# Tables of the pooled stage rebuilt from a word part, small products and transposes moved, in an eight-core language-model kernel

## The chip, the cores and the metric

The kernel runs on the 8 cores of one Trainium2 chip, every core on its own 4 of 32 sequences, with no exchange between them. The metric is the device time of one execution in microseconds, which is that of the slowest core.

## What is computed

Tokens (32 sequences of 256, ids 0 to 63) go through three layers:

```python
# layer 1, the "tower": chunks of C = 8 tokens, D = 128
h     = emb[chunks] + pos
local = h + mlp2(ln(h), lw1, lb1, lw2, lb2)            # gelu inside
summ  = local.mean(axis=2) @ pool_w + pool_b           # one vector a chunk
for _ in range(3):                                     # messages among 5 neighbouring chunks
    agg  = mean over 5 lags of mlp2([hmsg, nbr], msg_*)
    hmsg = ln(hmsg + mlp2([hmsg, agg], upd_*))
logits = ln(local + hmsg @ bc_w + bc_b) @ head_w       # h: (32, 256, 64)
h = h + attention(layernorm(h))                        # linear attention, 8 heads, chunks of 128
h = h + shared_expert(layernorm(h)) + top-2 of 8 experts
```

## The kernel before

Every engine's program is written out by hand in the order in which it runs, and semaphores join them. There is no scheduler: what stands first in an engine's list runs first.

**The tower as tables.** With 64 words and 8 places there are only 512 different rows `h`. A core holds them as 4 tables of 128 rows (`htab`, rows on partitions). `local` and its pooled image are computed once for the 512 rows, and tokens pick rows of them by products with a 0/1 matrix (`onehot`). The path to the first summary `hT` is:

1. SyncE (SP) queues the loads: `words_sb`, `sm` (identity, biases), `tw` columns 0 to 640 (`ld_mlp`), `ids_sb` (two), the rest of `tw` (`ld_tow`), `cst` (`ld_cst`). After the first `pool_mm` it queues the weights of the later layers.
2. VectorE (DVE) adds `htab`, takes its statistics, GpSimd (POOL) takes the root (`rstd_t`), and DVE writes the normalized `xt`.
3. TensorE (PE) meanwhile transposes `htab` (4 products with the identity), which DVE copies to `hcols`; the same products stay in PSUM as the start of `local`. `keep_warm` is a row of products of zeros that nothing reads.
4. PE transposes `xt`; ScalarE (ACT) scales it to `lnT`; PE folds `lw2` with `pool_w` into `w2p`, then multiplies `lnT` by `lw1` (`mlp1`); ACT takes the gelu into `g1`.
5. PE adds, per table, `hcols` x `pool_w` and `g1` x `w2p` in PSUM (`pool_mm`).
6. ACT writes that as f16 `top_p`, DVE writes what f16 left over as `table_p`, and PE multiplies both by `onehot` (`summ`). ACT makes `hT` (`h_ready`). Between 5 and 6 PE has five small products for later (`small_mm`), three of whose results ACT copies ahead of `hT`.

**The rounds** (`ROUNDS` = 3). Each goes `hT`, PE, ACT `a_sb`, DVE `pre`, ACT gelu, PE (`t_u`), DVE `upre`, ACT `gu`, PE (`t_r`), ACT `square`, POOL `rstd_u`, DVE `rtok`, PE transpose, ACT `hT`. In round 0 PE also computes the two halves of `local` (`local_layer`), which ACT copies out.

**Attention and experts** go in two halves of the tokens. In the first half (h = 0) PE computes queries, keys and values, scores (`b_scores`), the state (`b_state`), outputs (`b_outputs`), and `b_project`; DVE and POOL mask the scores. The transposes of the second half (`a_transposes(1)`) stand behind `b_state(0)`. After the outputs of half 0, ACT copies them in two pieces (`b_output_copies`, `o32`), PE projects, DVE adds the residual (`h_res`, L1205), takes the statistics, POOL the root, DVE writes `xn2`, PE transposes it (`c_transposes(0)`, L638), and the experts start with `l1(0, 0)`.

Of the kernel before, what the change touches and what calls it, by code (L numbers as in the profile page):

```python
# [24 lines left out]
P = 128  # L25
# [24 lines left out]
def position(t):  # L50
# [21 lines left out]
T_L1, T_PW, T_L2T, T_L2, T_MA, T_MB, T_M2T, T_UA, T_UB, T_U2T, T_BCT, T_HW, T_END = (  # L72
    0, 256, 384, 640, 896, 1024, 1152, 1280, 1408, 1536, 1664, 1792, 1856)
# [28 lines left out]
def build(nc, ids, words, small, consts, towerw, attnw, w1, w2, out):  # L102
    with ExitStack() as ctx:
# [45 lines left out]
        hcols = sb("hcols", [P, 4, P])  # L149
# [5 lines left out]
        top_p = sb("top_p", [P, POS // 2, DT], F16)  # L155
        table_p = sb("table_p", [P, POS // 2, DT], F16)
# [205 lines left out]
        def _(pe):  # L362
# [11 lines left out]
            pe.wait_ge(s("ld_small"), 16)  # L374
            pe.wait_ge(s("htab_ready"), 2)
            for k in range(4):
                i = mm(PS[:, local_bank(k // 2), k % 2 * P:(k % 2 + 1) * P], htab[:, k, :], ident, start=k % 2 == 0, stop=False)
                if k % 2 == 1:
                    i.then_inc(s("hcol_mm"), 1)
            keep_warm(6, 4, 512, True)  # L380

            for k2 in range(2):
# [3 lines left out]
                keep_warm(6, 2, 256, True)  # L386
# [4 lines left out]
            mm(PS[:, B_FOLD, 256:257], tw[:, T_PW:T_PW + P], tb[:, B_L2:B_L2 + 1]).then_inc(s("w2p_mm"), 1)  # L391
            for k in range(2):
# [4 lines left out]
                if k == 1:  # L397
                    pe.wait_ge(s("w2p_ready"), 2)
                pe.wait_ge(s("hcols_ready"), k + 1)
                for c in (2 * k, 2 * k + 1):  # L400
                    mm(PS[:, pool_bank(k), c % 2 * P:(c % 2 + 1) * P], hcols[:, c, :], tw[:, T_PW:T_PW + P],
                       start=c % 2 == 0, stop=False)
            for k2 in range(2):
                for f in range(2):
                    pe.wait_ge(s("g1_ready"), 2 * k2 + f + 1)
                    for k in (2 * k2, 2 * k2 + 1):
                        i = mm(PS[:, pool_bank(k2), k % 2 * P:(k % 2 + 1) * P], g1[:, f, k * P:(k + 1) * P], w2p[:, f, :],
                               start=False, stop=f == 1)
                i.then_inc(s("pool_mm"), 1)


# [3 lines left out]
            mm(PS[:, B_SMALL, 384:384 + P], tw[:, T_U2T:T_U2T + P], center)  # L415
            mm(PS[:, B_SMALL, 192:193], tw[:, T_UB:T_UB + P], tb[:, B_M2:B_M2 + 1])
            pe.wait_ge(s("gh_ready"), 1)
            mm(PS[:, B_SMALL, 0:D], center, gh[:, :])
# [1197 lines left out]
```

## Time and profile before

| | |
|---|---|
| median of 3 runs | 119.98 us |
| the runs | 118.93, 119.98, 120.29 us |
| the profiled execution | 120.21 us |
| its slowest core's span (core 5) | 118.7 us |
| around the span | 1.5 us |
| the cores' spans | 115.7 to 118.7 us |
| PE, DVE, ACT, POOL busy | 106.6, 67.2, 66.2, 41.2 us |

The span goes from a core's first to its last instruction. The granted clock is the share of TensorE's full 2.4 GHz that the chip lets it have: 1.00, or 0.50, which is 1.2 GHz. All rows are of core 5 unless a group names another core, and a row's first number is its start in microseconds from the span's start. An f32 product of 128x128 columns shows as two records, so "x4" can be two products.

### The profile page before, as it was taken

To read this page: it belongs to the slowest core of one execution; us is meant where nothing else is said; L and a number is where in the kernel's file an instruction comes from. 1 tells how busy PE (TensorE), PEld (TensorE's weight loads), DVE (VectorE), ACT (ScalarE), POOL (GpSimd) and SP (SyncE) were. 2 spreads that over 40 slices of the span, in tenths; PEclk is the share of its full clock that TensorE was granted. 3 is DMA by queue.
4 is the path that set the end of the run, shared out by engine and by line. 5 is a ranking of instruction groups with operands and counts; after the bars stand their busy time and mean duration, and the time that the engine had idled before them with its cause. 6 is when DMAs were issued, how large, how long until landed. Compare 5 with 4: busy or idle time off the path is not lost.

```text
span 118.7 us, 2806 instructions; the slowest of 8 cores (115.7 to 118.7 us)
## 1 busy us (share of the span) xinstructions
PE 106.6 (90%) x841; PEld 59.7 (50%) x841; DVE 67.2 (57%) x204; ACT 66.2 (56%) x160; POOL 41.2 (35%) x56
## 2 busy tenths in 40 slices
PE   3689997999899898999994999997999999899992
PEld 1177997779687643445552452543344232243371
DVE  1471522053255539899857479961865599365341
ACT  5099647549463593485175577415677756457500
POOL 7351521030110167388504004700480298007500
PEclk9999999999999999999999599999999999999999
DMA  1993019993000000000000000000000000000011
GB/s 28 263 270 139 0 8 240 210 182 101 0 6 0 0 0 0 6 3 3 6 3 0 0 0 6 0 0 0 6 3 0 0 0 0 6 0 3 0 44 44
DMA packets 1774, 4.68 MB, mean 39 GB/s; under 512 B 224, under 2 KB 736, under 8 KB 1632
## 3 DMA queue, kind: packets, MB, share of 16 engines
q1 hardware_dynamic: 1760, 4.51, 15.2%
q8 instruction: 7, 0.11, 0.4%
q14 instruction: 7, 0.06, 0.2%
HBM read 4.24 MB, written 0.26 MB: 38 GB/s over the span
## 4 chain that ended last, share of the span: by engine, by line
PE 67%; DVE 10%; issue 7%; POOL 5%; ACT 4%; DMA 4%; DVEq 0%; SPq 0%; ACTq 0%; POOLq 0%
PE PS L364 63%; DMA sm<-in_small 4%; POOL rstd_f L1398 2%; ACT hT L799 2%; DVE mtok L1261 1%; DVE rw L1258 1%; PE PS L638 1%; ACT square L799 1%; POOL rstd_a L1398 1%; DVE rw L1256 1%; POOL rstd_u L1398 1%; PE PS L526 1%; PE PS L509 1%; DVE rmax L1252 1%; POOL rstd_c L1398 1%
## 5 line engine op out<-in xcount | busy, mean ns | idle before, releaser
L799 ACT ACTIVATE gring<-PS,sm 128x512 f32<-128x512 f32 x36 | 22.9, 682 | 12.8 <-PE PS L364 12.8
L364 PE MATMUL PS<-gring,w_sb 128*64 128x512 f32 x72 | 19.4, 616 | 0.5 <-DVE yacc L1284 0.5
L364 PE MATMUL PS<-idle 128*128 128x128 f16 (+2 forms) x111 | 17.6, 304 | 1.9 <-DVE idle L1036 1.9
L364 PE MATMUL PS<-xs,w_hi 128*128 128x512 f16 x36 | 14.3, 396 | 0.0
L364 PE MATMUL PS<-xs,w_lo 128*128 128x512 f16 x36 | 14.1, 393 | 0.0
L364 PEld LDWEIGHTS PS<-idle 128*128 128x128 f16 x111 | 9.2, 105 | 7.2 <-issue 4.4
L364 PEld LDWEIGHTS PS<-xs,w_hi 128*128 128x128 f16 x36 | 3.5, 98 | 12.2 <-issue 9.9
L1197 DVE TENSOR_TENSOR probs<-PS,decay 128x512 f32<-128x512 f32 x12 | 7.7, 680 | 2.1 <-PE PS L364 2.1
L1444 POOL TENSOR_TENSOR probs<-probs,decay 128x512 f32<-128x512 f32 x4 | 5.1, 1271 | 9.9 <-ACT probs L799 9.8
L1398 POOL TENSOR_TENSOR rstd_c<-ve_c,minus_half 128x2 f32<-128x2 f32 x4 | 2.8, 706 | 12.0 <-DVE ve_c L1028 12.0
L1459 POOL TENSOR_TENSOR yacc<-yacc,ytmp 128x512 f32<-128x512 f32 x3 | 3.8, 1269 | 8.4 <-DVE ytmp L1293 8.4
L1398 POOL TENSOR_TENSOR rstd_u<-ve_u,minus_half 128x1 f32<-128x1 f32 x3 | 1.7, 554 | 14.3 <-ACT square L799 14.3
L364 PEld LDWEIGHTS PS<-gring,w_sb 128*64 128x64 f32 x72 | 3.7, 134 | 4.2 <-issue 3.1
L799 ACT ACTIVATE square<-PS,eps_col 128x128 f32<-128x128 f32 x11 | 3.9, 375 | 2.7 <-PE PS L364 2.5
L799 ACT ACTIVATE qk_hi<-PS 128x512 f16<-128x512 f32 x8 | 4.2, 599 | 2.1 <-PE PS L364 2.0
L364 PE MATMUL PS<-probs,vx 128*32 128x128 f32 x128 | 5.4, 279 | 0.0
L799 ACT ACTIVATE xs<-PS 64x256 f16<-64x256 f32 (+1 forms) x6 | 2.7, 446 | 4.5 <-PE PS L638 2.3
L1110 DVE TENSOR_TENSOR pre<-PS,a_sb 128x128 f32<-128x128 f32 x12 | 2.7, 283 | 4.3 <-ACT a_sb L799 4.3
L799 ACT ACTIVATE o<-PS 64x256 f32<-64x256 f32 x4 | 1.5, 378 | 6.3 <-PE PS L364 6.3
L1272 DVE COPY mb<-PS 128x512 f32<-128x512 f32 x4 | 2.7, 689 | 4.0 <-PE PS L364 4.0
L364 PEld LDWEIGHTS PS<-xs,w_lo 128*128 128x128 f16 x36 | 3.6, 99 | 2.1
L364 PE MATMUL PS<-pre,w2u 128*128 128x128 f32 (+4 forms) x30 | 4.5, 290 | 0.0
(203 smaller groups left out, 231.2 us busy)
## 6 DMA issues: line engine op xcount, KB each, us to landing
w_raw<-in_w SPq DMA_DIRECT2D x2, 576.0 KB, 9.7
tw<-in_towerw SPq DMA_DIRECT2D x1, 608.0 KB, 7.0
w_sb<-in_w SPq DMA_DIRECT2D x1, 576.0 KB, 11.7
wa<-in_attnw SPq DMA_DIRECT2D x1, 388.0 KB, 6.4
words_sb<-in_words SPq DMA_DIRECT2D x1, 320.0 KB, 3.5
tw<-in_towerw SPq DMA_DIRECT2D x1, 320.0 KB, 6.5
cst<-in_consts SPq DMA_DIRECT2D x1, 272.0 KB, 7.1
ids_sb<-in_ids SPq DMA_DIRECT2D x2, 128.0 KB, 5.6
```

The lines of the kernel that those rows point to most:

```text
L364: return nc.tensor.matmul(o, lhsT, rhs, start=start, stop=stop, skip_group_check=True)
L509: nc.tensor.transpose(PS[:, B_TRN, 0:NCHUNK], rtok[:, :], ident).then_inc(s("t_T"), 1)
L526: i = nc.tensor.transpose(PS[0:D, t1_bank(h, c2), c2 * P:(c2 + 1) * P], xn[:, h, c2, :], ident)
L638: i = nc.tensor.transpose(PS[0:D, t2_bank(h, c2), c2 * P:(c2 + 1) * P], xn2[:, h, c2, :], ident)
L799: return nc.scalar.activation(o, i, f, **kw)
L1110: tt(pre[:, d, :], PS[:, B_NBR, N0 - d:N0 - d + NCHUNK], a_sb[:, :], ALU.add).then_inc(s("t_pre"), 1)
L1197: tt(probs[:, b, j, :].rearrange("p (a g c) -> p a g c", a=2, g=2), PS[:, score_bank(h, n), :].rearrange("p (a g c) -> p a g c", a=2, g=2) ...
L1252: ch.step(v.tensor_scalar(rmax[:, h, 3, :], rmax[:, h, 2, :], 1.0, None, ALU.add))
L1272: v.tensor_copy(mb[:, h, pr, :], PS[:, weight_bank(h, pr), :]).then_inc(s(f"m_loaded{h}{pr}"), 1)
L1398: g.tensor_tensor(rstd[key][:, cols], ve[key][:, cols], minus_half[:, cols], ALU.pow).then_inc(s("rstd_" + key), 1)
L1444: g.tensor_tensor(p, p, decay[:, 2 * j:2 * j + 2, :].rearrange("p (o g) c -> p o g c", o=1) .broadcast_to([P, 2, 2, CH]), ALU.mult).then_i ...
L1459: g.tensor_tensor(yacc[:, h, :], yacc[:, h, :], yraw(pr) if h == 0 else ytmp[:, pr % 2, :], ALU.add).then_inc(s("y_sum"), 1)
```

## The change

- **Word part.** `htab` is no longer transposed and multiplied. PE computes once `wpw` = word embeddings x `pool_w` (one product of 128 columns), and DVE adds it to each pooled table out of PSUM: `table32`, in f32, in the place of `top_p` and `table_p`. The places' share, a mean over the 8 places, goes into the bias (`posum`, `pbias`, one product of one column). `summ` is four f32 products with `onehot32`. For `local`, GpSimd adds words and places on the columns (`htabT`), and DVE adds that to the product (`local_copy`, formerly ACT). The transposed words and places travel in `tw`, whose first load grows from 640 to 776 columns.
- **Order in the prologue.** The first two transposes of `xt`, the folds with `wpw`, the last two transposes; DVE instead of ACT writes `lnT`; fillers change in number.
- **Small products.** Three stand behind `summ`; the two of `head_tables` go into round 0 ahead of `local_layer(0)`. ACT copies `w2u` and `updb1` behind `hT`, `u2c` ahead of `gu`.
- **Second half.** `a_transposes(1)` goes in two pieces around the first four scores. ACT copies one piece of the first half's outputs, DVE the other, between two of its `w1_low`. Ten fillers of 256 columns stand ahead of `c_transposes(0)`. `l1(0, 0)` goes in two halves of the columns.

```diff
-            for k in range(4):
-                i = mm(PS[:, local_bank(k // 2), k % 2 * P:(k % 2 + 1) * P], htab[:, k, :], ident, start=k % 2 == 0, stop=False)
...
-            keep_warm(6, 4, 512, True)
...
+            keep_warm(6, 6, 512, True)
+            transposes(0)
             pe.wait_ge(s("ld_mlp"), 16)
             for f in range(2):
-                mm(PS[:, B_FOLD, f * P:(f + 1) * P], tw[:, T_L2T + f * P:T_L2T + (f + 1) * P], tw[:, T_PW:T_PW + P])
...
+            mm(PS[:, 6, 256:256 + DT], tw[:, T_WT:T_WT + P], tw[:, T_PW:T_PW + P]).then_inc(s("wpw_mm"), 1)
+            transposes(1)
...
+            pe.wait_ge(s("posum_ready"), 1)
+            mm(PS[:, 1, 256:257], tw[:, T_PW:T_PW + P], posum[:, 1:2]).then_inc(s("pbias_mm"), 1)
...
+            for k2 in range(2):
+                pe.wait_ge(s("table_ready"), k2 + 1)
+                for k in (2 * k2, 2 * k2 + 1):
+                    i = mm(PS[:, B_SELF, 256:256 + NCHUNK], table32[:, k, :], onehot32[:, k, :], start=k == 0, stop=k == 3)
+            i.then_inc(s("summ"), 1)
...
                 elif r == 0:
+                    head_tables()
                     local_layer(0)
...
+                if i == 0:
+                    for k, part in enumerate(PARTS[0]):
+                        pe.wait_ge(s("xs2_lo"), k + 1)
...
             b_take_high(0)
-            keep_warm(3, 4, 512, True)
+            a_transposes(1, (range(0, 2),))
+            keep_warm(3, 3, 512, True)
             for n in range(4):
                 b_scores(0, n)
+            a_transposes(1, (range(2, 4),))
             b_state(0)
-            a_transposes(1)
...
             b_later_queries(1)
+            keep_warm(2, 10, 256, True, 256)
             c_transposes(0)
...
             for k in range(2):
-                act.wait_ge(s("xtT"), 2 * k + 2)
-                a(lnT[:, k * 256:(k + 1) * 256], PS[:, 4 * k, 0:256], bias=tb[:, B_LB:B_LB + 1],
...
-                for k in range(2):
+                for k in range(h + 1):
                     a(o32[:, h, :].rearrange("p (r b a i) -> p a b r i", r=POS, b=BH, a=2)[:, k],
...
+            def normal_copy(k):
+                dve.wait_ge(s("xtT"), 2 * k + 2)
+                v.tensor_scalar(lnT[:, k * 256:(k + 1) * 256], PS[:, 4 * k, 0:256], tb[:, B_LG:B_LG + 1], tb[:, B_LB:B_LB + 1],
...
             for k in range(2):
-                dve.wait_ge(s("top_p_ready"), k + 1)
-                v.scalar_tensor_tensor(table_p[:, 2 * k:2 * k + 2, :],
...
+                dve.wait_ge(s("pool_mm"), k + 1)
+                tt(table32[:, 2 * k:2 * k + 2, :], PS[:, pool_bank(k), 0:256].rearrange("p (c n) -> p c n", c=2),
...
+            w1_low(4)
+            dve.wait_ge(s("pv_done"), BH)
+            v.tensor_copy(o32[:, 0, :].rearrange("p (r b a i) -> p a b r i", r=POS, b=BH, a=2)[:, 1],
...
+            w1_low(5)
```

PE's list in the prologue of before, from the first fillers to the two table products (`idle` is the fillers' operand, `sm` holds the identity, `tw` the tower's weights):

```order
L364 MATMUL PS<-idle 128x512 x7
L364 MATMUL PS<-sm,htab 128x128 x4
L364 MATMUL PS<-idle 128x512 x4
L385 MATMUL PS<-sm,xt 128x128 x2
L364 MATMUL PS<-idle 128x256 x2
L385 MATMUL PS<-sm,xt 128x128 x2
L364 MATMUL PS<-idle 128x256 x2
L364 MATMUL PS<-tw 128x128 x2
L364 MATMUL PS<-sm,tw 128x1
L364 MATMUL PS<-lnT,tw 128x256 x2
L364 MATMUL PS<-tw,hcols 128x128 x2
L364 MATMUL PS<-lnT,tw 128x256 x2
```

And the same stretch of the changed kernel, as far as the products with `onehot32`:

```order
L366 MATMUL PS<-idle 128x512 x13
L379 MATMUL PS<-sm,xt 128x128 x2
L366 MATMUL PS<-tw 128x128 x3
L379 MATMUL PS<-sm,xt 128x128 x2
L366 MATMUL PS<-lnT,tw 128x256 x4
L366 MATMUL PS<-posum,tw 128x1
L366 MATMUL PS<-w2p,g 128x128 x8
L366 MATMUL PS<-onehot,table 128x128 x4
```

The products with `htab` and `hcols` and the 256-column fillers are gone; the folds stand between the two pairs of transposes.

PE's list around the first scores of before (`qk` are the scores, `vdec` the state, `sm,xn` the transposes of the second half):

```order
L364 MATMUL PS<-idle 128x512 x4
L364 MATMUL PS<-qk 128x128 x16
L364 MATMUL PS<-vdec,ktok 64x64 x2
L526 MATMUL PS<-sm,xn 64x128 x4
L364 MATMUL PS<-qk 128x128 x8
```

And now:

```order
L529 MATMUL PS<-sm,xn 64x128 x2
L366 MATMUL PS<-idle 128x512 x3
L366 MATMUL PS<-qk 128x128 x16
L529 MATMUL PS<-sm,xn 64x128 x2
L366 MATMUL PS<-vdec,ktok 64x64 x2
L366 MATMUL PS<-qk 128x128 x8
```

Two transposes moved ahead of the fillers, two between the scores and the state, one filler left.

DVE's list of the changed kernel between the masks of the first half and its residual, where before the two `w_lo` stood together:

```order
L1224 TENSOR_TENSOR probs<-PS,decay 128x512 x4
L1185 TENSOR_TENSOR xs<-PS,xs 64x8x4x16
L1125 SCALAR_TENSOR_TENSOR w_lo<-w_raw,w_hi 128x384
L1370 COPY o<-PS 64x2x8x16
L1125 SCALAR_TENSOR_TENSOR w_lo<-w_raw,w_hi 128x384
L1232 SCALAR_TENSOR_TENSOR h_res<-PS,h_pb 128x256
```

The copy of the outputs stands behind one `w_lo` and ahead of the other.

## Rows read from the trace of the kernel before

**Rows 1.** Spans and granted clock of two of the cores:

```profile
core 2: 116.0 us, clock 1.000
core 5: 118.7 us, clock 0.986
```

**Rows 2.** The page's shares of the chain that ended last:

```profile
PE 67%; DVE 10%; issue 7%; POOL 5%; ACT 4%; DMA 4%; DVEq 0%; SPq 0%; ACTq 0%; POOLq 0%
```

**Rows 3.** Timeline of PE, 6 to 18 us (start, length, records, idle before):

```profile
6.31 2.05 PE L364 MATMUL PS<-sm,htab 128*128 128x128 f32 x8 [1.29 <-DMA sm<-in_small]
8.15 1.91 PE L364 MATMUL PS<-idle 128*128 128x512 f16 x4
9.86 0.63 PE L385 MATMUL PS<-sm,xt 128*128 128x128 f32 x2
10.28 0.61 PE L364 MATMUL PS<-idle 128*128 128x256 f16 x2
10.71 0.41 PE L385 MATMUL PS<-sm,xt 128*128 128x128 f32 x2
...
11.76 1.11 PE L364 MATMUL PS<-lnT,tw 128*128 128x256 f32 x4
12.71 0.61 PE L364 MATMUL PS<-tw,hcols 128*128 128x128 f32 x4
...
14.46 1.95 PE L364 MATMUL PS<-w2p,g 128*128 128x128 f32 x16
```

**Rows 4.** The other engines in the same stretch:

```profile
7.95 1.11 DVE L1058 TENSOR_SCALAR xt<-htab,mv_t,rstd_t 128x128 f32<-128x128 f32 x4
...
10.59 1.19 ACT L799 ACTIVATE lnT<-PS,sm 128x256 f32<-128x256 f32 x2
...
16.51 0.38 ACT L799 ACTIVATE top_p<-PS 128x256 f16<-128x256 f32 x1 [0.51 <-PE PS L364]
...
16.99 0.42 DVE L1086 SCALAR_TENSOR_TENSOR table_p<-PS,top_p 128x256 f16<-128x256 f32 x1 [0.46 <-ACT top_p L799]
...
18.04 0.38 ACT L799 ACTIVATE hT<-PS,pbias 128x128 f32<-128x128 f32 x1
```

**Rows 5.** The first load of `tw`: its issue, then its size and time to landing:

```profile
1.95 0.42 SPq L335 DMA_DIRECT2D tw<-in_towerw  x1
...
tw<-in_towerw SPq DMA_DIRECT2D x1, 320.0 KB, 6.5
```

**Rows 6.** ACT of core 2, the first `hT`:

```profile
16.52 0.38 ACT L799 ACTIVATE hT<-PS,pbias 128x128 f32<-128x128 f32 x1
```

**Rows 7.** Round 0: PE's `local_layer(0)` and `t_r`:

```profile
21.53 1.04 PE L364 MATMUL PS<-g,tw 128*128 128x256 f32 x4
...
22.73 0.46 PE L364 MATMUL PS<-u2c,gu 128*128 128x128 f32 x2 [0.16 <-ACT gu L799]
```

**Rows 8.** The first half's scores to its projection, 52 to 60 us:

```profile
52.33 1.14 POOL L1473 TENSOR_SCALAR xn<-h_res,mv_a,rstd_a 128x64 f32<-128x64 f32 x2 [0.18 <-POOL rstd_a L1398]
...
53.69 0.42 PE L364 MATMUL PS<-vdec,ktok 128*64 128x64 f32 x4 [0.34 <-DVE vdec L1173]
54.03 0.63 PE L526 MATMUL PS<-sm,xn 128*64 128x128 f32 x4
54.59 0.41 PE L364 MATMUL PS<-qk 32*128 32x128 f16 x8
...
56.64 0.67 DVE L1197 TENSOR_TENSOR probs<-PS,decay 128x512 f32<-128x512 f32 x1
...
58.93 0.78 ACT L799 ACTIVATE o<-PS 64x256 f32<-64x256 f32 x2 [2.72 <-PE PS L364]
...
59.86 0.68 PE L364 MATMUL PS<-wa,o 64*64 64x64 f32 x16
```

**Rows 9.** PE's wait for the normalized rows of the experts:

```profile
63.63 0.50 PE L638 MATMUL PS<-sm,xn 128*64 128x128 f32 x2 [1.44 <-DVE xn L1152]
```

**Rows 10.** A stretch of half a microsecond: busy time of PE, PEld, DVE, ACT, POOL, then the clock:

```profile
65.50:66.00 0.50, 0.50 (x4) 0.35 (x3) 0.47 (x2) 0.50 (x2) 0.00 (x0) 0.50 0.00 0
```

More of the change, by code:

```diff
@@ L148, in build @@
         g1 = sb("g1", [P, 2, 4 * P])
-        hcols = sb("hcols", [P, 4, P])
+        htabT = sb("htabT", [P, 4, 2, VOCAB])
+        wpw = sb("wpw", [P, DT])
+        posum = sb("posum", [P, 2])
+        onehot32 = sb("onehot32", [P, POS // 2, NCHUNK])
+        table32 = sb("table32", [P, POS // 2, DT])
         w2p = sb("w2p", [P, 2, DT])
@@ L396, in _ @@
                        ).then_inc(s("mlp1"), 1)
[L397 to L402, printed above, removed]
+            pe.wait_ge(s("posum_ready"), 1)
+            mm(PS[:, 1, 256:257], tw[:, T_PW:T_PW + P], posum[:, 1:2]).then_inc(s("pbias_mm"), 1)
+            pe.wait_ge(s("w2p_ready"), 1)
+            pe.wait_ge(s("wpw_ready"), 1)
             for k2 in range(2):
@@ L414, in _, with head_tables @@
             mm(PS[:, B_SMALL, 256:256 + P], tw[:, T_M2T:T_M2T + P], tw[:, T_UB:T_UB + P])
[L415 removed]
             mm(PS[:, B_SMALL, 192:193], tw[:, T_UB:T_UB + P], tb[:, B_M2:B_M2 + 1])
[L417 to L428 removed]
+            mm(PS[:, B_SMALL, 384:384 + P], tw[:, T_U2T:T_U2T + P], center).then_inc(s("small_mm"), 1)
+            def head_tables():
+                pe.wait_ge(s("small_read"), 3)
+                pe.wait_ge(s("gh_ready"), 1)
+                mm(PS[:, B_SMALL, 0:D], center, gh[:, :])
+                mm(PS[:, B_SMALL, 64:64 + D], fb_bc[:, :], tw[:, T_HW:T_HW + D]).then_inc(s("small_mm"), 1)
             def local_layer(k2):
@@ L520, in _, with a_transposes @@
                     i.then_inc(s("a_mm"), 1)
-            def a_transposes(h):
-                for part in PARTS[h]:
+            def a_transposes(h, parts=None):
+                for part in PARTS[h] if parts is None else parts:
                     for c2 in part:
@@ L1125, in _ @@
                 if r == 0:
+                    local_copy(1)
                     dve.wait_ge(s("decay_raw"), 1)
@@ L1408, in _ @@
                 power("t", k + 1, PAIRS[k])
+            pool.wait_ge(s("ld_mlp"), 16)
+            for o in range(2):
+                g.tensor_tensor(htabT[:, :, o, :],
+                                tw[:, T_WT:T_WT + VOCAB].rearrange("p (o v) -> p o v", o=1).broadcast_to([P, 4, VOCAB]),
+                                tw[:, T_POS + 4 * o:T_POS + 4 * o + 4].rearrange("p (k o) -> p k o", o=1)
+                                .broadcast_to([P, 4, VOCAB]), ALU.add).then_inc(s("htabT_ready"), 1)
             pool.wait_ge(s("ld_tow"), 16)
```

139 lines of the change are left out of this document (73 added, 66 removed).

## The prediction

> **What bounds the kernel now.** I read the cores first [rows 1], because the time is that of the slowest. Core 5 spans 118.7 us at a mean clock of 0.986, core 2 spans 116.0 at 1.000: the reader is to see that cores with one program differ by 2.7 us. The chain that ended last [rows 2] is TensorE for 67%, and VectorE, the next engine, has 10%, so time is won mainly where TensorE has less to do, or where it runs at its full clock. The timeline then tells where core 5 loses its 2.7 us. Its first `hT` starts at 18.04 [rows 4], that of core 2 at 16.52 [rows 6]. From there to the end core 5 takes 118.7 - 18.04 = 100.7 us and core 2 takes 116.0 - 16.5 = 99.5. So 1.5 us of the 2.7 are lost in the prologue and 1.2 behind it.
>
> The loss behind it is the clock. TensorE waits 1.44 us for the normalized rows of the experts [rows 9], and some time later the granted clock stands at 0.50 [rows 10], which is 1.2 GHz, while TensorE is busy throughout the half microsecond. On core 2 it stays at 1.00 all along [rows 1]. In the prologue, TensorE goes on late on core 5, since `sm` lands late: the wait is 1.29 us [rows 3]. It is at 1.2 GHz up to about 10.7: the pair of transposes at 9.86 takes 0.63, the one at 10.71 takes 0.41 [rows 3].
>
> **The prologue, worked out on core 5.** The start at 6.31 hangs on `sm` and stays. Six fillers of 512 columns follow. Four of them took 1.71 us (8.15 to 9.86), so six take 2.56, to 8.87. `xt` is no cover problem: before, the first of its four was written from 7.95 [rows 4], behind a copy of `hcols` that goes. The first two transposes take 0.42 at the low clock (9.86 to 10.28 [rows 3]), to 9.29. The first load of `tw` was issued at 1.95 and landed 6.5 us later, at 8.45 [rows 5]; 136 columns more are 68 KB on 320, and at the size-proportional upper end 6.5 x 68/320 = 1.4 us would land it at 9.85. The lower end is 0. The loads ahead of it take most of those 6.5 us and don't grow, so I take 0.3, and 8.75 is in time. Three f32 products of 128 columns (two folds and `wpw`) take, by the same low-clock pace of 0.21 for one of them, 0.63 at least, and by the eight records at 6.31, which are four products in 1.84 us, 0.46 each or 1.38. I take the latter: 10.67. The last two transposes, at the clock that rose at 10.7, take 0.24, to 10.9. DVE has written the first `lnT` by then. Four `mlp1` products go at 0.95 for two (11.76 to 12.71 [rows 3]), 1.9 in all, to 12.8, the one-column product adds 0.14, and the eight pooled products 1.95 [rows 3], to 14.9. The gelus of ACT lie beside them.
>
> Behind it, before: wait, `top_p` at 16.51, `table_p` at 16.99, done 17.41, `hT` 18.04 [rows 4], which is 1.63 behind the end of the pooled products (16.41). Now: 0.1 to DVE, one add of 0.42 (the price of `table_p` [rows 4]), 0.1 back, two f32 products of 0.24 (1.95 for eight), 0.2 for their end and the step to ACT: 1.3. So `hT` starts at 16.2 in place of 18.04, which is -1.85. Its bounds are -0.6 (where `tw` lands late, the first table waits for it: 9.85 in place of 8.87 + 0.42) and -2.5 (a core whose clock is up early, as is core 2 where all cold prices halve). DVE has more in the prologue: two `lnT`, `wpw`, the sum of places and a second 512-column compare are, by 0.42 for 256 columns, some 2.2 us, and two `hcols` copies of 0.42 go. Its wait of 0.46 ahead of the second `table_p` [rows 4] and the longer one ahead of the first are the cover. If it is gone, it costs what it is late, up to 0.5.
>
> The Trainium skill ("VectorE: DVE Perf Modes", Specifications) says that VectorE sits closer to SBUF and ScalarE closer to PSUM, which speaks against moving `lnT` and an output copy from ACT to DVE. By the rows, ACT took 1.19 for two `lnT` and DVE 0.42 for one table of the same 256 columns from PSUM [rows 4], so I expect no loss; by the rule each moved piece would be slower.
>
> **Round 0.** The three small products stand in the time in which TensorE waits for `hT`, and the ACT copies behind it: 0. `head_tables` (two narrow f32 products, by the 0.24 of a full one some 0.4 together) stands ahead of `local_layer(0)`, which held TensorE from 21.53 for 1.04, and `t_r` then waited 0.16 for ACT [rows 7]. So 0.4 goes in and 0.16 plus the overlap of the pipelined end are the cover: between 0 and +0.4, I take +0.1. `local_copy` on DVE comes behind `upre` and behind `rtok`. The latter pushes DVE's `decay` product by 0.45, in the time in which the chain runs over TensorE's transpose, `hT` and the first products of round 1, so 0. If that cover is gone it costs 0.45 once.
>
> **The second half.** Before, TensorE came to the state at 53.69 after a wait of 0.34, and the four transposes then stood from 54.03 to 54.59 [rows 8]. Now two of them and one filler less (0.28 against 0.21) stand before the scores, in the place of fillers, so they cost 0.07 at most. The other two fill the wait for the state; their rows come from POOL, which ends at 53.47 [rows 8], so they end near 53.8 and the state is late by 0.1. That is -0.56 + 0.1 = -0.46. The masks are next: DVE ends the last at 57.31 [rows 8], and TensorE needs it for its last four-product group only, so I take -0.4, with -0.1 and -0.5 as the bounds. Then the copies of the outputs: 0.78 for two one after the other on ACT, 0.4 for two at once, -0.35. Behind them stands `b_project` at 59.86 [rows 8], with two query products ahead of it that end at the same time; I take -0.2, bounds 0 and -0.38. DVE finds `w1_low(4)` done by 58.6. Together -0.6.
>
> The expert start in two halves of the columns: TensorE can begin behind the first of two DVE pieces of 0.42. It has fillers until then, so between 0 and -0.3; I take -0.15.
>
> **The clock.** Ten fillers of 256 columns, 1.07 us at full clock (half the price of 512 columns, 0.43 at the low clock), fill the wait of 1.44 [rows 9] but for 0.4. On core 2 the same wait was not followed by a fall, so it is a near thing already, and I expect the clock to stay up: -1.2, the difference between 100.7 and 99.5 worked out above, bounds 0 and -1.2.
>
> The Trainium skill ("TensorE: Matmul & The Clock Gate", Part 1) says that the default state is throttled, that activity releases it, and that its watch is free-running, so the moment differs from run to run. That cores 2 and 5 part in the same wait agrees. By that rule the same holds for the new, barer prologue, which is a rival below.
>
> **The sum**, against the profiled execution's own time: 120.21 - 1.85 + 0.1 - 0.6 - 0.15 - 1.2 = 116.5. That execution is 0.23 above the median of the runs (119.98), so the median comes to 116.3.
>
> **Rivals.**
> 1. *The clock falls all the same* on the slowest core, in this wait or a later one. For it: TensorE still has 0.4 us without work there and the c-chain of transposes has gaps. Against it: three quarters of the wait are filled. Then 116.3 + 1.2 = 117.5.
> 2. *The prologue loses its clock.* The 256-column fillers between and behind the transposes are gone [rows 3], and TensorE meets two waits in a row, for `xt` and for the load of `tw`. A core that had risen early falls to 1.2 GHz, and the 3.4 us of `mlp1` and pooled work take up to twice as long, of which half is lost against core 5's present course: 116.3 + 1.7 = 118.0. Against it: on core 5 the fillers leave no gap.
> 3. *The second half gives nothing*, because DVE's masks, or its copy behind `w1_low(4)`, end last: 116.3 + 0.5 = 116.8.
> 4. *Slower.* TensorE isn't granted its full clock before round 0 is over, as its work is thinned out by waits. From `mlp1` to `summ` 1.9 + 1.95 + 0.5 = 4.3 us double, in round 0 another 1.5 us of the chain, and the clock term of 1.2 is not won either, since a thin stretch falls again: 116.3 + 4.3 + 1.5 + 1.2 = 123.3. It decides from 3.7 us of such loss on. Against it: core 5 rose at 10.7 even with 1.29 us of wait [rows 3], and the work behind is dense.
>
> **How the numbers follow.** My forecast 0.50, rival 1 0.20, rival 2 0.12, rival 3 0.14, rival 4 0.04. About 1% is what a measurement of this kernel tells from no change, so faster means under 118.8. The forecast, rivals 1 and 3 and half of rival 2 are there, with bits taken off for mis-sized terms: faster 0.88, same 0.08, slower 0.04. The range: with the prologue at -2.5, the second half at -0.9 and the split at -0.3 the sum is 1.1 lower, 115.2; I take 115.0. Upward it takes in rivals 1 and 3 and rival 2's 118.0: 118.3.
>
> **What would show it.** In the changed kernel's profile, on the slowest core: `hT` starts near 16.2; the two adds of 0.42 follow the pooled products at once; `t_r` of round 0 stands 4.7 to 4.9 us behind the start of `hT` (before 4.69); the scores' second group follows the state without transposes between; `b_project` starts 41.3 us behind `hT` (before 41.8); the clock reads 1.00 where rows 10 had 0.50; from `hT` to the end it takes 98.9 us in place of 100.7. Wrong would be: a clock of 0.50 between 10 and 16 us, a TensorE wait for `tw` above 0.5 us on the slowest core, or DVE starting the adds more than 0.3 us behind the pooled products.

## The result, and the profile after

The changed kernel takes 119.72 us (median of 20 runs, 117.91 to 121.10), the kernel before, run beside it, 119.69 (20 runs, 118.86 to 120.79 and one of 128.38). The comparison gives a ratio of 0.992 (0.989 to 0.994); like every ratio below it leaves out runs in which one die is slower or which lie over 1.5% above the kernel's fastest (11 of the changed kernel's 20, 4 of the 7 in experiment 1, 5 of the 10 in experiments 2 and 11), so a ratio can lie below what the medians give. So the change brings about 0.8% where nothing goes wrong and nothing in the median. The prediction was 116.3, with a range of 115.0 to 118.3: the time is 3.4 us above the one and outside the other.

The profiled execution took 117.91 us. I read its cores first, as before [rows 1].

```profile
core 0: 116.3 us, clock 0.999
...
core 7: 115.4 us, clock 0.995
```

All eight lie within 0.9 us, while before they spread over 3.0. Over the 20 runs the picture differs: the median core with a clock of 1.00 (0.995 or more) spans 115.9, but in 13 of the runs at least one core spans more than 117.7 (20 cores of 160), and the time is that core's. I call such a core *late*. Of the 20 late cores 15 have a mean clock of 0.986 or less and 5 one of 1.00. The median of the slowest core is 118.2, and with 1.5 to 1.6 around the span that is the 119.7; in the seven runs without a late core it is 116.9.

The prologue on core 0, the slowest of this execution (TensorE's rows, then DVE's two adds and ACT's `hT`), answers to [rows 3, 4]:

```profile
5.77 2.72 PE L366 MATMUL PS<-idle 128*128 128x512 f16 x6 [0.76 <-DVE htab L1045]
8.30 0.70 PE L379 MATMUL PS<-sm,xt 128*128 128x128 f32 x2
8.99 1.48 PE L366 MATMUL PS<-tw 128*128 128x128 f32 x6
10.30 0.38 PE L379 MATMUL PS<-sm,xt 128*128 128x128 f32 x2
10.52 2.07 PE L366 MATMUL PS<-lnT,tw 128*128 128x256 f32 x8
...
13.89 0.43 DVE L1101 TENSOR_TENSOR table<-PS,wpw 128x256 f32<-128x256 f32 x1
14.70 0.42 DVE L1101 TENSOR_TENSOR table<-PS,wpw 128x256 f32<-128x256 f32 x1 [0.39 <-PE PS L366]
...
16.05 0.37 ACT L814 ACTIVATE hT<-PS,pbias 128x128 f32<-128x128 f32 x1 [2.46 <-PE PS L366]
```

and its load of `tw`, by size and time to landing, to [rows 5]:

```profile
tw<-in_towerw SPq DMA_DIRECT2D x1, 388.0 KB, 6.9
```

Core 0 doesn't wait for this load, but cores 1, 3, 4 and 6 do, by 0.37 to 0.91 us (core 3 below), where in the kernel before no core did:

```profile
9.36 0.91 PE L366 MATMUL PS<-tw 128*128 128x128 f32 x6 [0.91 <-DMA tw<-in_towerw]
```

The same products take 1.48 on core 0 and 0.90 to 0.91 on the other seven, so core 0 is the only one that runs this stretch at the slow pace on which the forecast rests.

`hT` starts at 16.05, near the 16.2 that was forecast, and the adds follow the pooled products. But the fair reader compares all cores: first `hT` at 15.1 to 16.05 (median 15.55), before at 16.2 to 18.04 (median 16.5). The typical core wins 1.0, not 1.85.

From `hT` to the end core 0 takes 116.3 - 16.05 = 100.25 us, and the other seven the same within 0.1. Forecast were 98.9, and the cores of before whose clock stayed up took 99.5. The loss has one place. Here is c1, the normalization ahead of the second half's experts (DVE, POOL, then TensorE's transposes, core 0):

```profile
79.61 0.42 DVE L1232 SCALAR_TENSOR_TENSOR h_res<-PS,h_pb 128x256 f32<-128x256 f32 x1 [2.33 <-PE PS L366]
80.50 0.60 DVE L1022 BATCH_NORM_STATS2 st_c<-h_res 128x6 f32<-128x64 f32 x4 [0.46 <-DVE h_res L1232]
82.48 3.12 DVE L1179 TENSOR_SCALAR xn<-h_res,mv_c,rstd_c 128x64 f32<-128x64 f32 x4
...
83.00 2.55 POOL L1487 TENSOR_TENSOR g<-g,mb 128x512 f32<-128x512 f32 x2
...
83.83 0.41 PE L643 MATMUL PS<-sm,xn 128*64 128x128 f32 x2
84.48 0.27 PE L643 MATMUL PS<-sm,xn 128*64 128x128 f32 x1 [0.24 <-DVE xn L1179]
85.74 0.27 PE L643 MATMUL PS<-sm,xn 128*64 128x128 f32 x1 [1.00 <-DVE xn L1179]
```

The same place in the kernel before, on its core 2, whose clock stayed up:

```profile
80.46 0.42 DVE L1205 SCALAR_TENSOR_TENSOR h_res<-PS,h_pb 128x256 f32<-128x256 f32 x1 [2.30 <-PE PS L364]
80.98 0.61 DVE L1016 BATCH_NORM_STATS2 st_c<-h_res 128x6 f32<-128x64 f32 x4
83.32 1.94 DVE L1152 TENSOR_SCALAR xn<-h_res,mv_c,rstd_c 128x64 f32<-128x64 f32 x4
...
83.49 1.27 POOL L1450 TENSOR_TENSOR g<-g,mb 128x512 f32<-128x512 f32 x1
85.12 1.27 POOL L1450 TENSOR_TENSOR g<-g,mb 128x512 f32<-128x512 f32 x1 [0.36 <-ACT mb L799]
...
84.67 1.01 PE L638 MATMUL PS<-sm,xn 128*64 128x128 f32 x4
```

Four short columns `xn` on DVE meet two products g x mb of 1.27 us on POOL. The durations of the single columns say what happens (least, median and greatest of the four, in ns; first after, then before):

```profile
L1179 DVE TENSOR_SCALAR xn<-h_res,mv_c,rstd_c x4: 307/741/1348, 82.5 to 84.2; 128x64 f32<-128x64 f32 x4
```

```profile
L1152 DVE TENSOR_SCALAR xn<-h_res,mv_c,rstd_c x4: 302/304/1270, 83.3 to 85.0; 128x64 f32<-128x64 f32 x4
```

A column takes 0.30 us, or 1.17 to 1.35 when a product runs. Before, one of the four was stopped: POOL's second product waited 0.36 for ACT's `mb`, and the rest slipped through that gap. After, the products stand back to back, two columns are stopped, and TensorE waits 1.00 for the last. The Trainium skill ("SBUF — State Buffer", Who interferes with whom) says that VectorE and GpSimd share one pair of ports, that `tensor_scalar` may take it, and that whoever comes second then blocks for the other's whole instruction. By that rule a stopped column waits for what is left of a product of 1.27, and the rows agree: it takes 0.9 to 1.05 more than its own 0.30.

Why do the products now stand back to back? The statistics `st_c` start 0.46 behind `h_res`, with no releaser but the instruction ahead of them (before, 0.1). So POOL's `rstd_c`, which stands ahead of the products, is later against ACT, and `mb` is there when the first product ends. My first theory had three parts: this collision costs 1.1 us on every core; the clock gain is real; and the late cores come from the first load of `tw`.

The clock's place of before [rows 9, 10] is filled, and the granted clock of core 0 reads 1.00 from 62 to 68. After, on core 0, fillers, then the two pairs of transposes:

```profile
59.80 1.27 PE L366 MATMUL PS<-idle 128*128 128x256 f16 x10
...
61.32 0.49 PE L643 MATMUL PS<-sm,xn 128*64 128x128 f32 x2 [0.25 <-DVE xn L1179]
62.00 0.49 PE L643 MATMUL PS<-sm,xn 128*64 128x128 f32 x2 [0.19 <-DVE xn L1179]
```

### The profile page after: what moved, and what is told of

It is laid out like the page before. It is cut to its first block, busy times and chain, and to the rows that moved or that the text cites. A ratio compares the mean times of both kernels' runs of the same rounds, so it can differ in the third digit from the quotient of the medians.

```text
span 116.3 us, 2810 instructions; the slowest of 8 cores (115.4 to 116.3 us)
## 1 busy us (share of the span) xinstructions
PE 105.6 (91%) x836; PEld 58.5 (50%) x836; DVE 71.0 (61%) x210; ACT 63.3 (54%) x154; POOL 43.1 (37%) x58
## 4 chain that ended last, share of the span: by engine, by line
PE 63%; DVE 13%; issue 8%; POOL 5%; ACT 4%; DMA 3%; DVEq 1%; ACTq 0%; POOLq 0%
PE PS L366 60%; DMA words_sb<-in_words 3%; DVE xn L1179 3%; POOL rstd_f L1429 2%; DVE mtok L1288 1%; POOL rstd_c L1429 1%; DVE rw L1285 1%; ACT hT L814 1%; ACT square L814 1%; PE PS L529 1%; POOL rstd_a L1429 1%; DVE rw L1283 1%; POOL rstd_u L1429 1%; PE PS L512 1%; DVE rmax L1279 1%
## 5 line engine op out<-in xcount | busy, mean ns | idle before, releaser
L366 PE MATMUL PS<-idle 128*128 128x128 f16 (+2 forms) x118 | 18.1, 300 | 2.6 <-DVE idle L1042 1.9
L366 PE MATMUL PS<-xs,w_hi 128*128 128x512 f16 (+1 forms) x37 | 13.9, 377 | 0.2 <-DVE qk L1192 0.2
L366 PE MATMUL PS<-xs,w_lo 128*128 128x512 f16 (+1 forms) x37 | 13.7, 373 | 0.0
L1474 POOL TENSOR_TENSOR rmax<-euler,rmax 128x4 f32<-128x4 f32 x2 | 2.0, 1006 | 6.8 <-DVE rmax L1274 6.8
```

What stands on the lines that cost most here:

```text
L366: return nc.tensor.matmul(o, lhsT, rhs, start=start, stop=stop, skip_group_check=True)
L1474: g.tensor_tensor(rmax[:, h, 2, :], euler[:, :], rmax[:, h, 1, :], ALU.pow).then_inc(s("r_exp"), 1)
```

## The experiments

For each I give the time, the ratio to the kernel before run on the same chip, and two numbers that part theories: the **tail**, from the second round's `hT` to the end of the core (before 92.1 on cores whose clock stayed up and 93.1 to 93.4 where it fell; after 92.9 to 93.0), and the share of late cores (more than 1.8 us above that kernel's median core with a clock of 1.00).

**1. The second product held.** POOL's second product waits for the last `xn` column.

```diff
                 pool.wait_ge(s("y_used"), pr + 2)
+                if pr == 1:
+                    pool.wait_ge(s("c_xn"), 2 * C2)
```

> The changed kernel with one wait more: POOL's second product of expert weights (weigh_unit(1)) waits until DVE has written all normalized rows xn2 of the second half. Collision theory: in the changed kernel POOL runs two such products back to back (2.55 us) over DVE's four xn2 of the second half, the third and fourth come late, and TensorE waits 1.0 + 0.24 us for them on all 8 cores. Then this kernel's four transposes there run in one piece as before, hT to the end takes 99.1 us on an undisturbed core (changed kernel 100.2, before 99.5), and the time falls to about 0.98 of before. Clock theory (the gain is lost only on the core whose clock comes up late or falls): the wait on the rows is covered elsewhere, hT to the end stays at 100.2 and the time at 0.99 to 1.00 of before.

118.59 us (median of 7, one of which took 163.85 and isn't read), ratio 0.979 (0.974 to 0.984). The tail is 91.9 on six cores, 91.8 on core 2 and 92.0 on core 1, and the median core spans 114.85 against 115.9. The four columns take 2.08 in place of 3.12, and the second product waits 0.42 for them (core 0):

```profile
82.24 2.08 DVE L1179 TENSOR_SCALAR xn<-h_res,mv_c,rstd_c 128x64 f32<-128x64 f32 x4
84.46 1.27 POOL L1489 TENSOR_TENSOR g<-g,mb 128x512 f32<-128x512 f32 x1 [0.42 <-DVE xn L1179]
```

The collision is shown, with its price: 1.05 us. In the six runs that are read 4 cores of 48 are late.

**2. The prologue's part alone.** The changed kernel with all edits behind the rounds taken back (transposes in one piece, both output copies on ACT, no ten fillers, the experts' start in one piece).

```diff
-            a_transposes(1, (range(0, 2),))
-            keep_warm(3, 3, 512, True)
+            keep_warm(3, 4, 512, True)
...
-            keep_warm(2, 10, 256, True, 256)
```

> The changed kernel with its second half undone (transposes in one piece behind the state, both output copies on ACT, four fillers, no ten fillers, l1(0,0) in one piece). Place theory: the prologue alone brings the first hT about 0.9 us earlier on an undisturbed core (15.5 in place of 16.4), from hT on the course is that of before and hT to the end is 99.5 if POOL and DVE don't collide, 100.7 if the collision comes with the prologue's code. Clock theory: the prologue makes the clock's rise less sure, so that at least one core has hT at 17 or later in most executions and the time is 1.00 of before though undisturbed cores gain.

119.20 (median of 10), ratio 0.987 (0.983 to 0.991). The median core with a clock of 1.00 spans 115.2, before 116.0: -0.8. The tail is 92.3 (92.5 on one core), and 93.3 where the clock fell, which it did on 34 of 80 cores. No gap of 0.46 stands ahead of `st_c` here, and only one `xn` column is stopped, as before: the four take 1.94. Core 5 is late: it waits 1.7 us for `tw` and its clock falls at 9.

**3. The second half's part alone**, on the kernel before (the same edits the other way round).

> The kernel before with the second half of the change alone. Place theory: the first hT stays at 16.2 to 18.0; the residual h_res stands 0.33 us nearer to hT than before, hT to the end is 99.0 to 99.2 on an undisturbed core without a collision and 100.2 with it, so the collision tells whether it comes from this half. The ten fillers: no core falls to 1.2 GHz at 62 to 68 us, where 5 of 8 did in the profile of before, and the time is 0.99 of before. Clock theory: cores still fall elsewhere, time 1.00.

119.69 (median of 12), ratio 0.998 (0.995 to 1.001). None of 96 cores has a mean clock of 0.99 or less, where in the kernel before 96 of 168 have; but the tail is 93.0 on every core. Here `st_c` follows `h_res` by 0.1, and the collision comes all the same, since DVE reaches `xn` 0.2 behind the first product in place of 0.2 ahead of it. So two different small shifts lead to the same stop of the last column, and most of the fillers' gain of 1.2 is eaten by it. No core of the 96 is late.

```profile
83.25 1.27 POOL L1466 TENSOR_TENSOR g<-g,mb 128x512 f32<-128x512 f32 x1
83.44 2.77 DVE L1164 TENSOR_SCALAR xn<-h_res,mv_c,rstd_c 128x64 f32<-128x64 f32 x4
...
84.90 1.26 POOL L1466 TENSOR_TENSOR g<-g,mb 128x512 f32<-128x512 f32 x1 [0.37 <-ACT mb L811]
86.35 0.27 PE L640 MATMUL PS<-sm,xn 128*64 128x128 f32 x1 [0.91 <-DVE xn L1164]
```

**4. Four fillers ahead of the wait for `tw`.**

```diff
             transposes(0)
+            keep_warm(6, 4, 256, True)
             pe.wait_ge(s("ld_mlp"), 16)
```

> The changed kernel with four fillers of 256 columns put back between the first two transposes of xt and the wait for tw. Clock theory: the thin stretch of TensorE between 7 and 9.5 us is what lets the clock come late or fall in the prologue on one core of 8 in most executions; filled, the late cores (spans of 118 and more) go and the time falls by 1 to 1.5 us. Collision theory: the clock there doesn't decide, undisturbed cores stay at 115.7 and the time at 0.99 to 1.00 of before, with 0 to 0.4 us more where the fillers delay the fold.

118.62 (median of 6), ratio 0.988 (0.985 to 0.991). 2 of 48 cores were late (after: 20 of 160), too few to tell. The median core is 0.3 slower. One late core waited 1.45 for `tw` behind the fillers and its clock fell. This settles nothing: the load came late here too, and the fillers covered only part of the wait.

**5. Both products held.** As 1, but for both values of `pr`, so that the first product waits too.

```diff
                 pool.wait_ge(s("y_used"), pr + 2)
+                pool.wait_ge(s("c_xn"), 2 * C2)
```

> The changed kernel with both of POOL's products g x mb held until the four normalized columns xn of c1 are written (before, only the second was held). Collision theory: no xn column runs while a product of 1.27 us runs, so the four columns take under 1.2 us instead of 2.08 (one product held) and 3.12 (none held); TensorE's wait of 0.26 us on xn between the two pairs of transposes goes, the products then end where they did (near 85.8 on a core whose second hT starts at 23.2), and from the second hT to the end it takes 91.6 us, 0.3 less than the 91.9 with one product held: ratio to the kernel before 0.976. Rival, VectorE's columns are slow for a reason of their own (the later start of the statistics): they stay near 2 us and the time from the second hT stays at 91.9 or rises, since the products come 1 us later: ratio 0.979 to 0.985.

117.37 (median of 6), ratio 0.975 (0.969 to 0.981). The columns take 0.30 each and the tail is 91.3 to 91.4, 0.2 to 0.3 better than expected:

```profile
L1179 DVE TENSOR_SCALAR xn<-h_res,mv_c,rstd_c x4: 304/307/315, 81.3 to 82.2; 128x64 f32<-128x64 f32 x4
```

The rival, that the columns are slow for a reason of their own, falls.

**6. The second half's part alone, with the second product held** (experiment 3 with the edit of 1).

> The kernel before with the second half's part of the change alone, and POOL's second product held until xn is written. Without the hold this kernel took 93.0 us from the second hT to the end on every core, against 92.1 on the cores of the kernel before whose clock stayed up and 93.1 to 93.3 on those where it fell. Collision theory: xn's fourth column is no longer stopped, the time becomes 92.0, cores span 116.0, ratio 0.989. Rival, the second half's part loses its 0.9 us elsewhere (the split of the transposes, the fillers): it stays at 93.0, ratio 0.998.

119.08 (median of 10), ratio 0.991 (0.988 to 0.995). Its profiled execution took over 242 us and isn't read. In the nine other runs the median core spans 116.1, against 117.0 without the hold: the 0.9 come back. No clock fell on 72 cores, and none of them is late.

**7. Transposes and fillers ahead of the wait for `tw`** (on 1).

```diff
             transposes(0)
+            transposes(1)
+            keep_warm(6, 4, 256, True)
             pe.wait_ge(s("ld_mlp"), 16)
...
-            transposes(1)
```

> The changed kernel with the second product held, and with the prologue's transposes of xt columns 2 and 3 and four fillers ahead of the wait for the tower weights instead of behind the folds. Theory of the late cores: in the runs so far one core in eight or so waits 1.7 to 2.0 us for the tower weights with nothing to do, its clock falls to 0.50 for some 4 us, and its second hT starts at 24.7 to 25.2 instead of 22.1 to 23.9; more work ahead of that wait shortens the idle stretch by 0.3 to 0.8 us, so fewer cores fall; cores with weights in time lose 0 to 0.2. Slowest core then 115.3 instead of 116.8 in the median: ratio 0.972. Rival 1, a late load is late whatever TensorE does: the same share of cores is late, median as with the hold alone, ratio 0.979. Rival 2, VectorE's and TensorE's order at the first layer suffers (the folds come later, w2p is late): every core's second hT is 0.3 later, ratio 0.982.

117.73 (median of 6), ratio 0.982 (0.978 to 0.987). No core of 48 was late, but the median core is 115.5 against 114.85 in experiment 1: 0.65 slower. Rival 2 has the ratio right, and the late cores go as the theory said. The slowest core spans 116.2 in the median, against 116.8 in experiment 1 without its run of 163.85, and the ratio is 0.3% worse, inside both intervals. So it isn't shown whether this insurance, which every core pays for, is worth its price.

**8. VectorE's instructions moved by eight places.** Eight fills of one column at DVE's start, into a buffer that nobody reads.

```diff
             v.memset(idle[:, :], 0.0).then_inc(s("idle_ready"), 1)
+            for k in range(8):
+                v.memset(pad[:, k:k + 1], 0.0)
```

> The changed kernel with eight VectorE fills of one column (0.06 us each) at its start, which write a buffer that nothing reads and do nothing but move every later instruction of VectorE eight places on. Theory, the 0.46 us between h_res and the statistics of c1 comes from where the instructions lie in the program: the gap moves elsewhere, the statistics follow h_res by 0.1 us as in the kernel before, POOL's products part again by 0.3, and from the second hT to the end it takes 92.0 to 92.3 instead of 92.9: ratio 0.983. Rival, the gap belongs to a wait or to the data there: it stays 0.46 and the time 92.9, ratio 0.991.

117.77 (median of 10), ratio 0.982 (0.979 to 0.986). The idle time ahead of `st_c` is gone, POOL's products part again by 0.35, and the tail is 92.1 to 92.3 (core 0):

```profile
79.11 0.42 DVE L1235 SCALAR_TENSOR_TENSOR h_res<-PS,h_pb 128x256 f32<-128x256 f32 x1 [2.34 <-PE PS L367]
79.64 0.61 DVE L1023 BATCH_NORM_STATS2 st_c<-h_res 128x6 f32<-128x64 f32 x4
...
81.97 1.94 DVE L1182 TENSOR_SCALAR xn<-h_res,mv_c,rstd_c 128x64 f32<-128x64 f32 x4
...
82.14 1.28 POOL L1490 TENSOR_TENSOR g<-g,mb 128x512 f32<-128x512 f32 x1
83.78 1.27 POOL L1490 TENSOR_TENSOR g<-g,mb 128x512 f32<-128x512 f32 x1 [0.35 <-ACT mb L815]
```

Work of 0.06 us a piece that computes nothing makes the kernel 1% faster. So the gap of 0.46 hangs on what stands ahead of it in VectorE's program, and this gap is what set off the double stop in the changed kernel.

**9. The tower's loads one behind the other** (on 5). The four loads behind the first piece of `tw` (1,136 KB) are issued when the small inputs have landed.

```diff
+            sp.wait_ge(s("ld_small"), 16)
             for o in range(2):
                 sp.dma_start(ids_sb[64 * o:64 * o + 64, 0:POS // 2, :].rearrange("p c n -> p (c n)"),
```

> The changed kernel with both products held (117.37 us, 91.35 us from the second hT to the end, slowest core 115.9 in the median), and with the four loads behind the first piece of the tower weights (ids twice, the rest of the tower weights, the constants: 1,136 KB) issued only when the small inputs have landed, near 5.3 us instead of 2.4. Theory, the late cores are late by the first piece of the tower weights, which shares the transfer engines with those 1,136 KB: it then lands in 4.5 to 6 us instead of 5.6 to 7.9, TensorE waits less for it, no core falls to clock 0.50 in the prologue, the second hT starts at 22.0 to 23.3 on nearly all cores, slowest core 114.6: ratio 0.964. Rival 1, the load is late by the memory that all eight cores read at once: landing times stay as they are, ratio 0.975. Rival 2, ids and the rest of the tower weights now come too late for the onehots and the small tables (wanted at 12.9 and 13.9): hT later by 0.5 or more, ratio 0.980.

116.50 (median of 6), ratio 0.970 (0.966 to 0.974). The first piece lands 4.9 to 5.6 us after its issue on the eight cores, in experiment 5 6.0 to 7.6. No core of 48 is late, and the six runs lie within 0.9 us. The slowest core spans 114.9 in the median (115.85 in 5). The landing times, of one profiled execution each, are what the theory said, so rival 1 falls, and the ratio leaves rival 2 out. The theory's own ratio, 0.964, lies outside the interval too, and what is late next shows: on core 5 TensorE waits 0.82 for DVE's table. That none of 48 is late, against 4 of 48 in experiment 5, is alone little evidence.

```profile
tw<-in_towerw SPq DMA_DIRECT2D x1, 388.0 KB, 5.1
```

The load is above (size, time to landing), TensorE's timeline on the same core below.

```profile
8.24 0.90 PE L367 MATMUL PS<-tw 128*128 128x128 f32 x6
...
14.54 1.13 PE L367 MATMUL PS<-onehot,table 128*128 128x128 f32 x8 [0.82 <-DVE table L1102]
```

**10. The word part in a load of its own** (on 5): the first piece is 320 KB again, 68 KB follow, and only what needs these waits for them. The last two transposes move ahead of the `wpw` product, so it is not the load alone that differs.

```diff
-            sp.dma_start(tw[:, 0:T_L2], towerw[:, 0:T_L2]).then_inc(s("ld_mlp"), 16)
+            sp.dma_start(tw[:, 0:T_WT], towerw[:, 0:T_WT]).then_inc(s("ld_mlp"), 16)
+            sp.dma_start(tw[:, T_WT:T_L2], towerw[:, T_WT:T_L2]).then_inc(s("ld_wt"), 16)
...
+            transposes(1)
+            pe.wait_ge(s("ld_wt"), 16)
             mm(PS[:, 6, 256:256 + DT], tw[:, T_WT:T_WT + P], tw[:, T_PW:T_PW + P]).then_inc(s("wpw_mm"), 1)
-            transposes(1)
```

> The changed kernel with both products held, and with the 136 columns of the word and position part (68 KB of the 388 KB) in a load of their own behind the first piece of the tower weights, which is then the 320 KB it was before the change; only the word fold, the position sum and POOL's sums wait for the second load. Theory, the change made its own first load later (median landing 6.9 us against 6.1 before) and with it the late cores: the first piece lands at 5.1 to 7.1 again, fewer cores fall to clock 0.50 ahead of the first fold, second hT 0.3 earlier in the median, slowest core 115.2: ratio 0.970. Rival, the size is nothing and the spread is the memory's: landing 5.6 to 7.9, ratio 0.975, or 0.977 as the added load's start takes 0.4 us of the queue.

116.31 (median of 6), ratio 0.967 (0.963 to 0.972). The first piece lands after 4.2 to 7.4 us, in the median 5.95 against 6.7 in experiment 5; 2 cores of 48 are late. This and 9 are the best versions of the study, 3% below the kernel before; the two were not tried together.

**11. Without the ten fillers.**

```diff
-            keep_warm(2, 10, 256, True, 256)
```

> The changed kernel without the ten fillers ahead of the first half's second transposes. Clock theory: in the kernel before 96 of 168 cores fell to 0.50 there (over 21 runs), in every kernel with the fillers none did, in the one without the second half's part 34 of 80 did. Without them TensorE waits some 1.4 us there again, about half of the cores fall and take 0.9 to 1.0 us longer from the second hT to the end (93.9 instead of 92.9), the others are unchanged, slowest core 0.5 later: ratio 0.995. Rival, the split of the second half's transposes alone fills TensorE enough and the fillers do nothing: no core falls, ratio 0.991.

120.42 (median of 10), ratio 0.997 (0.991 to 1.002). On all eight cores TensorE again waits 1.45 for `xn`. On cores 0, 2 and 5 the clock falls, and the tail is 94.1 to 94.2; on the other five it is 92.9 to 93.0. Core 5's two pairs of transposes, and a stretch just behind them (columns as in [rows 10]):

```profile
60.32 0.49 PE L643 MATMUL PS<-sm,xn 128*64 128x128 f32 x2 [1.45 <-DVE xn L1178]
61.00 0.62 PE L643 MATMUL PS<-sm,xn 128*64 128x128 f32 x2 [0.19 <-DVE xn L1178]
```

```profile
62.00:62.50 0.50, 0.50 (x4) 0.16 (x2) 0.30 (x1) 0.45 (x2) 0.00 (x0) 0.50 0.00 0
```

31 of 80 cores have a mean clock of 0.99 or less; in the changed kernel 18 of 160 have, and in experiments 3, 6 and 9, which have the fillers, none of 216. A mean doesn't tell where the clock fell, and the tails do: in the nine profiled executions with the fillers that can be read no tail of the 72 is lengthened. The fall costs 1.2 us, and the fillers prevent it.

**12. Both products held in the kernel before**, nothing else.

> The kernel before with both products held until xn of c1 is written, nothing else. Collision theory: the columns already lost time to the products there (1.94 us for four, 1.21 in the changed kernel with both held); they take 1.2, TensorE's transposes come 0.7 earlier after the normalization, and from the second hT to the end it takes 91.6 on cores whose clock stays up instead of 92.1: ratio 0.995. Rival, that part was hidden in the kernel before and only the fourth column's wait of 1 us costs anything: 92.1, ratio 1.000.

119.41 (median of 10), ratio 0.995 (0.991 to 0.999). The columns take 0.97 together and the tail is 91.7 to 91.8 where the clock stayed up, 92.8 to 93.0 where it fell. The kernel before paid 0.4 for the collision already, and its rows showed it, in a group that I had not opened.

**The late cores.** They come with the new prologue: experiments 3 and 6, which have the fillers and the old one, show none in 168 cores, and their slowest core spans 1.2 and 1.4 more than their median core, against 2.3 in the changed kernel. So in the changed kernel the new prologue adds about 1 us to the spread, which is what it wins on the typical core. How much it adds isn't settled: in experiments 1, 4, 5 and 8, which have the same prologue or nearly so, 14 cores of 224 are late and the slowest core spans 0.9 to 2.0 more than the median one. No run makes a core late by force. Experiments 9 and 10 change the load, 4 and 7 the work ahead of the wait, and the profiled executions show the course. Core 1 of experiment 1 (second `hT` at 25.1, the other cores 22.5 to 23.9), its load and then its timeline:

```profile
tw<-in_towerw SPq DMA_DIRECT2D x1, 388.0 KB, 7.8
```

```profile
7.35 0.56 PE L379 MATMUL PS<-sm,xt 128*128 128x128 f32 x2 [0.37 <-DVE xt L1058]
9.86 1.62 PE L366 MATMUL PS<-tw 128*128 128x128 f32 x6 [1.95 <-DMA tw<-in_towerw]
11.27 0.63 PE L379 MATMUL PS<-sm,xt 128*128 128x128 f32 x2
11.69 2.57 PE L366 MATMUL PS<-lnT,tw 128*128 128x256 f32 x8
...
17.73 0.37 ACT L814 ACTIVATE hT<-PS,pbias 128x128 f32<-128x128 f32 x1 [2.45 <-PE PS L366]
```

Its granted clock, in stretches of half a microsecond:

```profile
9.00:9.50 0.50, 0.00 (x0) 0.00 (x0) 0.00 (x0) 0.07 (x1) 0.00 (x0) 1.00 0.74 192
...
10.00:10.50 0.50, 0.50 (x3) 0.50 (x4) 0.00 (x0) 0.00 (x0) 0.50 (x2) 0.50 0.90 350
...
13.00:13.50 0.50, 0.50 (x4) 0.45 (x3) 0.50 (x3) 0.33 (x1) 0.00 (x0) 0.93 0.00 0
```

The load lands at 9.8, TensorE has stood idle for 1.95, the clock stands at 0.50 (1.2 GHz) from 10 to 13, the transposes take 0.63 in place of 0.38, and `hT` is 1.7 later than on core 0 of the changed kernel. The wait itself is 0.9 of it (9.86 against 8.99), the clock most of the rest. Core 5 of experiment 2 (1.7 us of wait) and core 7 of experiment 4 (1.45) went the same way. One late core in experiment 5 had the slow transposes (0.64 at 11.14) while its granted clock read 1.00, as had core 0 of the changed kernel (1.48 for the folds); why, stays open, as do the five late cores at clock 1.00 in the changed kernel's runs, of which there is no trace. That the 15 others took the course above is argued from these other kernels' traces.

## Why the prediction was wrong, step by step

- **Prologue, -1.85: wrong as a term of the slowest core's time.** On core 0, the slowest of the profiled execution, `hT` came at 16.05, forecast 16.2; but the forecast was worked out on core 5, where it came at 15.43. Core 5 of before was late by an accident of one execution, `sm` landing late, and the change doesn't remove such accidents. The typical core won 0.8 (experiment 2) to 1.0. The working asked where the load lands on core 5, took +0.3 for the 68 KB more, and declared it in time; the landings over eight cores spread over 5.6 to 7.3 us (before 5.1 to 7.1), the median rose by 0.8 (before 6.15, after 6.95), and the changed order puts TensorE's wait for them ahead of nearly everything, which half of the cores met in the profiled execution. This is the first step that failed. The bound of -0.6 for a late `tw` was wrong in itself: 9.85 in place of 8.87 + 0.42 is 0.56 later, which leaves -1.3. **Rival 2**, a prologue that loses its clock, is the likely course of 11 of 20 runs, those in which a late core has a lowered mean clock; in two more the late core reads 1.00. Over all runs the slowest core lies 2.3 us above the median one (118.2 against 115.9). I gave this rival 0.12 and 1.7. "On core 5 the fillers leave no gap" was evidence from one core against a thing that happens to one core in eight.
- **Round 0, +0.1: nothing was lost.** `t_r` stands 4.66 behind `hT`, before 4.69, just under the forecast's 4.7 to 4.9.
- **Second half, -0.6, and the experts' start, -0.15: too large, and the wrong sign in the whole.** `b_project`'s result `h_res` came 42.28 behind `hT`, before 42.61: -0.33, forecast -0.5. The cleanest pair is 5 and 12, where no column is stopped: the tail is 91.3 to 91.4 with the change and 91.7 to 91.8 without it, so all that was changed behind the prologue gives 0.4. With one column stopped on both sides the part gives 0.4 beside the new prologue (tail 91.9 in experiment 1, 92.3 in 2) and nothing that shows beside the old one (span 116.1 in 6, 116.0 before). With the collision it costs 0.9 (experiment 3). This is the second step that failed, and no rival named it: the forecast looked at what each moved piece does to the next, and not at two engines far behind whose order in time rested on 0.2 to 0.36 us.
- **Clock, -1.2: right in mechanism and size.** With the fillers no core of a profiled execution lost its clock there; without them (experiment 11) three of eight did, at 1.2 us each. Rival 1 fell.
- **"From `hT` to the end it takes 98.9": measured 100.25.** The 1.35 between are 1.05 of collision (experiment 1) and 0.3 of mis-sized second half.
- **The sum.** The changed kernel without the collision has a median core of 114.85, which with 1.6 around it is 116.45. The forecast of 116.3 is thus about the time of a core that is neither late nor stopped a second time at c1, and in part by luck: in experiment 1 the typical `hT` starts at 15.7, not 16.2, and from there to the end it takes 99.3, not 98.9. Two losses are missing from the sum: 1.05 at c1, and the 2.3 by which the slowest core exceeds the median one. Experiments 9 and 10, in which the spread is 0.5 to 0.6 and c1 gives 0.5 more, run at 116.5 and 116.3.
- `lnT` took DVE 0.54 a piece, ACT before 1.19 for two: no loss, but 0.12 above my 0.42, of which at most 0.15 shows, as TensorE's wait for `lnT` on three cores. The Trainium skill's sentence that was weighed there ("VectorE: DVE Perf Modes", Specifications), that ScalarE sits closer to PSUM, made no difference for this move.

## What to carry to other kernels

With eight cores the time is the slowest core's, so a term is worked out on the typical core and the spread is priced apart: list every load that a core waits for with its landing time on all cores, and ask what the latest one does to the clock. When VectorE and GpSimd both work on SBUF within the same 2 us, read the greatest duration of the short instructions, not the group's mean; here one that was four times the least had been stopped, and which one was stopped hung on a few tenths that edits far upstream had moved. A wait that puts the long instruction of the idle engine behind the short ones of the engine on the path cost nothing here and made the result independent of such tenths.

## What the hardware showed that I had not expected

- A VectorE column of 0.30 us took up to 1.35 beside one GpSimd product of 1.27. Products that waited for the columns, by 0.42 us (the second alone, experiment 1) or 0.79 (both, experiment 5), shortened the tail by 1.05 and 1.55 us.
- VectorE stood idle for 0.46 us between two instructions with nothing to wait for, on all eight cores, and the gap left when eight tiny instructions were put ahead, which with the collision gone too was 1% of the kernel's time. That it is the fetching of instructions is a guess that no run isolates: a 16 KB load of instructions starts at 80.1 on core 0, in the gap, but at 78.2 on core 2, well ahead of the same gap at 79.25. The Trainium skill ("Runtime: NRT & Kernel Launch", Instruction fetch mechanics) says that each engine's program is streamed in blocks and that the cost at a block's border is mostly hidden. If this gap is such a cost, it was not hidden here.
- The first load of 388 KB landed in 4.9 to 5.6 us when 1,136 KB were issued behind it 3 us later, and in 5.6 to 7.9 when they followed at once. Here the later loads slowed the one that was waited for.
